# Joined parities, paired PSUM banks, fewer TensorE products and a new order of issue in a fused audio-tower kernel

### What does this kernel compute?

```python
# x: (64, 250, 64)
h = conv1d(x, cos(phases) * w_real - sin(phases) * w_imag)   # 16 taps, VALID: (64, 235, 64)
h = h + two_ssm_blocks(layernorm(h))
h = h + experts(layernorm(h))

def _ssm_block(x, ...):          # sequence length 1, so the scan is one step from state 0
    xn = _layernorm(x, lw, lb)
    xs, gate = jnp.split(xn @ iw + ib, 2, axis=-1)
    xc = _silu(xs * cw_last + cb)
    dbl = xc @ xw                # dt (16), Bm (64), Cm (64)
    dt = softplus(dt @ dw + db)
    y = dt * xc * sum(Bm * Cm) + dpar * xc
    return (y * _silu(gate)) @ ow + ob + res

def experts(x):                  # 8 experts, all computed; top 2 of the softmax weigh them
    for e in range(8):
        acc = acc + cw[:, e] * (gelu(x @ W1[e] + b1[e]) @ W2[e] + b2[e])
```

### What does the change do?

PSUM banks are declared in pairs, and the steps on both parities become one instruction over both banks. The expert bias becomes one float32r product over 48 rows (the weights' high, low and high parts against high, high and low parts of `b2`). The gate's three products per group become two, with high and low weights side by side. The state spread becomes two float32r products, of a high part copied by ScalarE and a low part from GpSimd. `by_state` writes to PSUM in place. Tap weights are built on 128 partitions, and some loads are issued from ScalarE. The loop of steps is replaced by a written-out order for fill and drain, and a loop of four chunks.

```diff
-        bank = [ctx.enter_context(nc.psum_tensor(f"bank{i}", [128, 512], F32)) for i in range(8)]
+        head, ring, hid, ysum = banks("head", 1), [banks("ring0", 2), banks("ring1", 2)], banks("hid", 2), banks("ysum", 1)
...
+        def both(a):
+            return a[:, :].rearrange("d (h w) -> d h w", h=2)
...
             def cw_in(e, c):
+                landed, free = held(16 * (c + 1)), held(2 * E * c - 2 * (E - 1 - e))
                 if e == 0:
-                    sp.wait_ge(cw_rows_in, 16 * (c + 1))
+                    sp.wait_ge(cw_rows_in, landed)
+                if not first(c):
+                    sp.wait_ge(prod_ready, free)
...
+            def gated(l, c):
+                pool.wait_ge(xc_ready[l], 2 * c + 2)
+                pool.wait_ge(sg_ready[l], 2 * c + 2)
+                pool.tensor_tensor(u0[l][:, :], xc[l][:, :], u0[l][:, :], ALU.mult).then_inc(u0_ready[l], 2)
+
+            def states_lo(l, c):
+                pool.wait_ge(bch_ready[l], c + 1)
+                reuse(pool, spread_done[l], 2 * c)
+                pool.tensor_tensor(bcl[l][:, :], bcp[l][:, :], bch[l][:, :].bitcast(F32), ALU.subtract)\
+                    .then_inc(bcl_ready[l], 1)
...
+            def weight_halves(c):
+                act.wait_ge(cwT_done, c + 1)
+                reuse(act, b2_done, c)
+                act.copy(cwH[:, :], HID[1][0:3 * EP, 0:W]).then_inc(cwH_ready, 1)
+
+            def states_hi(l, c):
+                act.wait_ge(bcp_ready[l], c + 1)
+                reuse(act, spread_done[l], 2 * c)
+                act.copy(bch[l][:, :], bcp[l][:, :]).then_inc(bch_ready[l], 1)
...
-            def gelu(e, h, c):
-                act.wait_ge(hid_done, 2 * E * c + 2 * e + h + 1)
+            def gelu(e, c):
+                act.wait_ge(hid_done, 2 * E * c + 2 * e + 2)
                 if e >= NGL or not first(c):
                     act.wait_ge(y_done, E * c + (e - NGL + 1))
-                act.activation(gl[e % NGL][:, half(h)], HID[h][:, 0:W], ACT.Gelu,
-                               bias=b1c[:, e:e + 1]).then_inc(gelu_done, 1)
+                act.activation(both(gl[e % NGL]), hid[:, :, 0:W], ACT.Gelu, bias=b1c[:, e:e + 1]).then_inc(gelu_done, 2)
...
+            def tap_weights():
+                dve.wait_ge(sin_ready, 1)
+                dve.wait_ge(real_in, 16 * len(real_loads))
+                link(dve.tensor_tensor(wk[:, 1:KH + 1, :], by_tap(wr_s), angle(0), ALU.mult))
+                dve.wait_ge(imag_in, 16 * len(imag_loads))
+                link(dve.tensor_tensor(wk2[:, :, :], by_tap(wi_s), angle(1), ALU.mult))
+                dve.tensor_tensor(wk[:, 1:KH + 1, :], wk[:, 1:KH + 1, :], wk2[:, :, :], ALU.subtract).then_inc(wk_ready, 1)
...
+            def by_state(l, c):
+                dve.wait_ge(spread_done[l], 2 * c + 2)
+                dve.wait_ge(dt_ready[l], 2 * c + 2)
+                dve.tensor_tensor(ring[l][:, :, 0:W], ring[l][:, :, 0:W], both(dt[l]), ALU.mult).then_inc(dbc_ready[l], 2)
...
+                dve.tensor_tensor(cwq[:, :, 4, :], weight, picked, ALU.mult).then_inc(cw_part, 1)
+                dve.tensor_tensor(cwq[:, :, 0, :].bitcast(F32R), weight, picked, ALU.mult).then_inc(cw_part, 1)
+                dve.tensor_tensor(cwq[:, :, 2, :].bitcast(F32R), weight, picked, ALU.mult).then_inc(cw_part, 1)
+                dve.wait_ge(cw_part, 3 * c + 3)
+                dve.tensor_tensor(cwq[:, :, 1, :].bitcast(F32R), cwq[:, :, 4, :], cwq[:, :, 0, :], ALU.subtract)\
+                    .then_inc(cw_ready, 1)
...
+            def product(e, c):
+                dve.wait_ge(gelu_done, 2 * E * c + 2 * e + 2)
                 dve.wait_ge(cwb_in[e], 16 * (c + 1))
+                dve.tensor_tensor(both(gl[e % NGL]), both(gl[e % NGL]), cwb[:, e, :, :], ALU.mult).then_inc(prod_ready, 2)
...
             def spread_states(l, h, c):
-                pe.wait_ge(bcp_ready[l], c + 1)
+                pe.wait_ge(bcl_ready[l], c + 1)
                 pe.wait_ge(dt_ready[l], 2 * c + h + 1)
-                pe.matmul(RING[l][h][:, 0:W], ones[rows(h), :], bcp[l][rows(h), :], start=True, stop=True)\
+                pe.matmul(RING[l][h][:, 0:W], onesr[rows(h), :], bch[l][rows(h), :], start=True, stop=False)
+                pe.matmul(RING[l][h][:, 0:W], onesr[rows(h), :], bcl[l][rows(h), :], start=False, stop=True)\
                     .then_inc(spread_done[l], 1)
...
                 for g in range(G):
-                    for n, (v, w) in enumerate(((ah, gwh), (ah, gwl), (al, gwh))):
-                        mm = pe.matmul(HID[0][0:U, g * EP:(g + 1) * EP], v[2][:, cols(g)],
-                                       w[:, :, :].rearrange("d p e -> d (p e)"), start=(n == 0), stop=(n == 2))
+                    for n, (v, w) in enumerate(((ah, gwc), (al, gwz))):
+                        mm = pe.matmul(HID[0][0:U, g * 2 * EP:(g + 1) * 2 * EP], v[2][:, cols(g)],
+                                       w[:, :, :, :].rearrange("d s p e -> d (s p e)"), start=(n == 0), stop=(n == 1))
...
             def expert_bias(c):
-                pe.wait_ge(cwT_ready, c + 1)
+                pe.wait_ge(cwH_ready, c + 1)
                 reuse(pe, acc_ready, c)
-                pe.matmul(YB[:, 0:W], b2z[:, :, :].rearrange("k p d -> k (p d)"), cwT[:, :], start=True, stop=False)\
-                    .then_inc(b2_done, 1)
+                pe.matmul(YB[:, 0:W], b2r[:, :], cwH[:, :], start=True, stop=False).then_inc(b2_done, 1)
...
-            run_steps(pe, step, 4)
+            tap_blocks(0)
+            transpose_x(0)
+            tap_blocks(1)
+            tap_blocks(2)
+            conv(0, 0)
+            conv(1, 0)
...
+            with pe.Fori(3, 7) as i:
+                spread_states(1, 1, i + 1)
+                conv(2, i + 3)
+                spread_states(0, 0, i + 2)
+                hidden(1, i)
+                spread_states(0, 1, i + 2)
...
```

More of the change, by code:

```diff
@@ new lines, in _ @@
+            cw_in(5, 2)
+            store(1)
+            load(6)
+            cw_in(6, 2)
+            cw_in(7, 2)
+            cw_out(3)
+            keep_c(5)
+            cw_in(0, 3)
+            keep_h2(3)
+            store(2)
+            cw_in(1, 3)
+            cw_in(2, 3)
+            cw_in(3, 3)
+            cw_in(4, 3)
+            cw_in(5, 3)
+            cw_in(6, 3)
+            cw_in(7, 3)
+            load(7)
+            keep_c(6)
+            with sp.Fori(3, 7) as i:
+                keep_h2(i + 1)
+                load(i + 5)
+                cw_out(i + 1)
+                cw_in(0, i + 1)
+                cw_in(1, i + 1)
+                cw_in(2, i + 1)
+                store(i)
+                cw_in(3, i + 1)
+                cw_in(4, i + 1)
+                cw_in(5, i + 1)
+                cw_in(6, i + 1)
+                cw_in(7, i + 1)
+                keep_c(i + 4)
@@ new lines, in _ @@
+            ln_rows(0, 0)
+            gated(0, 0)
+            states_lo(0, 0)
+            outer_rows(1)
+            ln_rows(0, 1)
+            ln_rows(1, 0)
+            gated(1, 0)
+            gated(0, 1)
+            states_lo(1, 0)
+            residual(0)
+            states_lo(0, 1)
+            outer_rows(2)
+            ln_rows(2, 0)
+            ln_rows(0, 2)
+            ln_rows(1, 1)
+            gated(0, 2)
+            gated(1, 1)
+            residual(1)
+            states_lo(0, 2)
@@ new lines, in _ @@
+            states_lo(1, 1)
+            outer_rows(3)
+            ln_rows(0, 3)
+            ln_rows(1, 2)
+            ln_rows(2, 1)
+            gated(0, 3)
+            states_lo(0, 3)
+            residual(2)
+            states_lo(1, 2)
+            gated(1, 2)
+            ln_rows(0, 4)
+            outer_rows(4)
+            ln_rows(1, 3)
+            ln_rows(2, 2)
+            states_lo(0, 4)
+            states_lo(1, 3)
+            residual(3)
+            gated(1, 3)
+            gated(0, 4)
@@ new lines, in _ @@
+            ln_rows(2, 3)
+            ln_rows(0, 5)
+            outer_rows(5)
+            with pool.Fori(4, 8) as i:
+                ln_rows(1, i)
+                gated(1, i)
+                gated(0, i + 1)
+                residual(i)
+                states_lo(1, i)
+                states_lo(0, i + 1)
+                outer_rows(i + 2)
+                ln_rows(0, i + 2)
+                ln_rows(2, i)
+            ln_rows(1, 8)
+            residual(8)
+            gated(0, 9)
+            gated(1, 8)
@@ new lines, in _ @@
+            states_lo(1, 8)
+            states_lo(0, 9)
+            ln_rows(0, 10)
+            outer_rows(10)
+            ln_rows(1, 9)
+            ln_rows(2, 8)
+            residual(9)
+            gated(1, 9)
+            states_lo(0, 10)
+            gated(0, 10)
+            states_lo(1, 9)
+            ln_rows(0, 11)
+            outer_rows(11)
+            ln_rows(1, 10)
+            ln_rows(2, 9)
+            residual(10)
+            gated(0, 11)
+            states_lo(1, 10)
+            states_lo(0, 11)
@@ new lines, in _ @@
```

(259 more changed lines are left out.)

1956 lines of the change are left out of this document (1629 added, 327 removed).

### What did one profiled run look like?

One profiled execution on the slowest core, in us unless ns is written; L12 is line 12 of the kernel. 1 busy time (PEld: TensorE's weight loads), 2 busy tenths in 40 slices (PEclk: granted clock), 3 DMA queues, 4 the chain that ended last, 5 costly groups with the idle time before them and its releaser, 6 DMA issues.

```text
span 777.4 us, 13476 instructions
## 1 busy us (share of the span) xinstructions
PE 702.1 (90%) x4017; PEld 412.5 (53%) x4017; DVE 579.6 (75%) x1134; ACT 479.5 (62%) x778; POOL 214.2 (28%) x167
## 2 busy tenths in 40 slices
PE   2685889999999999999999999999999999988866
PEld 1554455655655555655555555555555556454432
DVE  3234558889697887879797887878797887898644
ACT  2053547676667576667667666767667676776544
POOL 3113233324242331214242332313242322403100
PEclk9786989999999999999999999999999999999978
DMA  5000003325160705234160706143160706051633
GB/s 112 21 14 27 0 26 92 124 70 184 35 217 25 225 1 170 81 108 143 41 210 25 226 0 195 56 119 132 46 205 25 226 6 228 5 205 47 214 127 112
DMA packets 59520, 80.17 MB, mean 103 GB/s; under 512 B 5172, under 2 KB 59368, under 8 KB 59496
## 3 DMA queue, kind: packets, MB, share of 16 engines
q1 hardware_dynamic: 59496, 79.88, 32.0%
HBM read 67.80 MB, written 4.33 MB: 93 GB/s over the span
## 4 chain that ended last, share of the span: by engine, by line
PE 76%; issue 8%; DVE 7%; ACT 5%; POOL 3%; DMA 1%; ACTq 0%; SPq 0%; DVEq 0%; POOLq 0%
PE bank L1050 13%; PE bank L939 13%; PE bank L1042 12%; PE bank L974 6%; PE bank L988 6%; PE bank L982 6%; PE bank L951 5%; PE bank L1001 3%; ACT gl L548 2%; PE bank L1017 2%; POOL lnr L435 2%; PE bank L1031 2%; PE bank L960 2%; PE bank L1006 1%; DVE al L715 1%
## 5 line engine op out<-in xcount | busy, mean ns | idle before, releaser
L548 ACT ACTIVATE gl<-bank,vcol 128x472 f32<-128x472 f32 x256 | 154.9, 651 | 107.0 <-PE bank L1042 87.6
L824 DVE TENSOR_TENSOR gl<-gl,cwb 128x472 f32<-128x472 f32 x256 | 167.9, 684 | 18.6 <-DMA cwb<-cw_rows 12.6
L435 POOL TENSOR_TENSOR lnr<-lnve,nhalf 118x8 f32<-118x8 f32 x48 | 87.2, 1825 | 294.0 <-DVE lnve L699 244.4
L1050 PE MATMUL bank<-gl,w2s 128*64 128x472 f32 x512 | 126.2, 576 | 0.0
L445 POOL TENSOR_TENSOR u<-xc,u 128x472 f32<-128x472 f32 x64 | 74.3, 1189 | 185.7 <-ACT u L515 185.7
L1042 PE MATMUL bank<-ah,w1h 64*128 64x472 f32 x256 | 63.4, 491 | 21.9 <-ACT gl L548 18.9
L1042 PEld LDWEIGHTS bank<-ah,w1h 64*128 64x128 f32 x256 | 24.4, 187 | 84.4 <-ACT gl L548 63.8
L1050 PEld LDWEIGHTS bank<-gl,w2s 128*64 128x64 f32 x512 | 33.8, 136 | 58.6 <-issue 47.3
L515 ACT ACTIVATE u<-bank,bias_g 128x472 f32<-128x472 f32 x64 | 38.2, 651 | 34.4 <-PE bank L974 34.4
L744 DVE TENSOR_TENSOR dt<-bank,dt 128x472 f32<-128x472 f32 x64 | 40.0, 646 | 24.0 <-PE bank L994 21.9
L982 PE MATMUL bank<-xc,xpw 128*64 128x472 f32 x256 | 56.1, 560 | 0.9 <-ACT u L515 0.7
(11 more groups left out here) (137 smaller groups left out, 1312.5 us busy)
## 6 DMA issues: line engine op xcount, KB each, us to landing
cwb<-cw_rows SPq DMA_DIRECT2D x128, 472.0 KB, 7.7
xs<-in_x_dram SPq DMA_DIRECT2D x16, 250.0 KB
cfd<-cf SPq DMA_DIRECT2D x16, 236.0 KB, 2.2
h2d<-h SPq DMA_DIRECT2D x16, 236.0 KB, 2.3
out_dram<-acc SPq DMA_DIRECT2D x16, 234.0 KB
w1f<-in_L_ffn_W_dram SPq DMA_DIRECT2D x2, 256.0 KB
cw_rows<-cwT SPq DMA_DIRECT2D x16, 29.5 KB, 1.6
wr_s<-in_L_tok_w_real_dram SPq DMA_DIRECT2D x1, 256.0 KB, 4.2
```

The costliest lines, as they stand in the source:

```text
L435: pool.tensor_tensor(lnr[:, i, :], lnve[:, i, :], nhalf[:, :], ALU.pow).then_inc(ln_r[i], 1)
L548: act.activation(gl[e % NGL][:, half(h)], HID[h][:, 0:W], ACT.Gelu, bias=b1c[:, e:e + 1]).then_inc(gelu_done, 1)
L824: dve.tensor_tensor(gl[e % NGL][:, half(h)], gl[e % NGL][:, half(h)], cwb[:, e, h, :], ALU.mult)\
L1050: mm = pe.matmul(YB[rows(p), 0:W], w2s[:, e, :], gl[e % NGL][:, half(p)], start=False, stop=(e == E - 1))
```

### What were the times without the change?

| | |
|---|---|
| time, median of 3 | 779.74 us |
| profiled execution | 779.23 us |
| its span | 777.4 us, 13476 instructions |
| PE (TensorE) busy | 702.1 us (90%), 4017 instructions |
| DVE (VectorE) busy | 579.6 us (75%) |
| ACT (ScalarE) busy | 479.5 us (62%) |
| POOL (GpSimd) busy | 214.2 us (28%) |
| chain that ended last | PE 76%, issue 8%, DVE 7%, ACT 5%, POOL 3%, DMA 1% |
| largest wait of PE | 18.9 us for `gl` from L548 |

### Did it help?

The edit hardly moved the run time (+0.49%).

The changed kernel takes 783.12 us (median of 7, 781.9 to 785.26) against 779.74 us (median of 7). The ratio is 1.0049, with a 95% interval of 1.0034 to 1.0064: slower by 0.5%, where 730 us was forecast.

The account below looks back on a forecast made before the run. The prediction took TensorE to bound the kernel, at 44 us per chunk. From 780 us it took 32 for TensorE work and 18 for fill, drain and the middle's order, giving 730 us, range 708 to 750.

Parts of the forecast that it names:

- 32 us of TensorE work removed: TensorE over sixteen chunks: cheaper bias, gate and state spread together save 2.0 us per chunk, 32 us in all.
- only TensorE's work or its 1.3 us of idle time per chunk moves the steady pace: Steady chunks of 44 us: TensorE, busy 427.4 of 440 us, was claimed to set the pace.
- the three terms: TensorE's savings per chunk: expert bias 0.8 us, gate 1.0, state spread about 0.2, together 2.0.
- The bias was to give 13 us: Expert bias on TensorE: one float32r product costs 0.25 us instead of 1.05, saving 0.8 us per chunk.
- The gate was to give 1.0 us per chunk: Gate on TensorE: eight products of twice the width replace twelve, each 0.25 us, saving 1.0 us per chunk.
- The spread was to give 3 us: State spread on TensorE: eight float32r products take 1.5 to 2.0 us against 1.85, saving about 0.2 per chunk.
- The clock was taken as given: TensorE over ten chunks, 200 to 640 us: taken to run at the full granted clock.
- Joining saves fixed costs on engines with slack; I count nothing: Joining both parities on ScalarE, VectorE and GpSimd: saves fixed costs on engines with slack, counted as nothing.
- The 10 us for fill and drain and the 8 for the middle's order: Fill and drain: tap weights, load queues and own order save 10 us; the middle's hand-placed order about 8.
- The feared rival: Spread: TensorE stands 2 us for each of two per chunk, 64 us more, 794 us; chance of slower 0.04.

### Why was the prediction wrong?

The forecast was 730 us, from 32 us of TensorE work removed and 18 us from a better order of fill, drain and middle. Measured were 783.1 us against 779.7.

**The main cause.** Most of the work went, but the time it freed was spent waiting or at half clock. TensorE's work at full clock, rebuilt from the records (each matmul's length less the tail that the next one overlaps), fell by 27.8 us, from 626.5 to 598.7; its idle time rose by 17.5 us, and what it lost at half clock rose by 16.4. Only the middle gained: from the end of the first chunk to that of the eighth the changed kernel is 20.3 us shorter. The fill gave back 7.5 us of it, nearly all at half clock, the chunks written out behind the loop 12.4 us, and the drain 6.4 us.

**The step that failed: "only TensorE's work or its 1.3 us of idle time per chunk moves the steady pace".** I read it from a busy share of 97%. That share counts each record with the tail that the next one overlaps; without the tails TensorE is occupied for 38.8 of the 43.5 us of a chunk, so that it stands for 4.7 us and not for 1.3. Two pairs of kernels show at full clock what work was worth. With the order of steps of the kernel before (the old order) and nothing joined, a chunk takes 43.5 us with the old products and 43.2 with the three cheaper ones: of 1.1 us of work removed, 0.3 came through (788.1 and 789.4 us in all). And with only the float32 spread put back into the changed kernel, 0.8 us more work per chunk in the loop and 14 us in all, the loop still took 42.1 us per chunk (783.8 us in all). These totals alone would prove less, since in both pairs the kernel with more work lost 11 to 15 us less to half clock. That the loop of the changed kernel is 1.4 us per chunk shorter than before needed its new order: the same operations in the old order take 43.7 us per chunk.

A trace of the kernel with the old order and the cheaper products shows how the gain went. From the first to the second expert's hidden product and on to the gate, TensorE's own list sets the pace, and the cheaper bias saved 0.6 us there (0.98 to 0.41), of which 0.3 was lost again before the next wait ended. The gate itself took 0.75 us in place of 1.15. In the kernel before, TensorE's own list filled the way from the gate to the first hidden product, 14.5 us. Now that product waits for the chain through VectorE and ScalarE that ends in the new copy of the weights' halves, and starts 14.9 us after the gate's end, so the 0.4 us of the gate were lost. The cheaper gate itself adds a step of 0.24 us at the head of this chain, where VectorE sums the high and low halves of the logits. The spread stands beside the Gelu of that expert, where TensorE has time to spare. One try to shorten the chain did not settle it: with GpSimd's product `gated` moved away from VectorE's gate steps the period stayed at 43.1 to 43.2 us (797.4 us in all), but `gated` then ran beside the clamp, on the same chain, which took 1.40 us in place of 0.41.

**The sizes of the three terms.** The sum of 32 us came near the 28 that went, but by luck, as its terms missed in opposite directions. The bias was to give 13 us; put back alone, in the old order, it was worth 9 us of work. The gate was to give 1.0 us per chunk and gave 0.4 (1.15 to 0.75 us): each record had been priced at its length of 0.25 us, while twelve of them follow each other within 1.15. The spread was to give 3 us, and put back alone in the changed kernel it was worth 14.

**The clock was taken as given.** I left the granted clock out of the sum. The stretches at half of full speed, 1.2 in place of 2.4 GHz, add up to 50.5 us before and 86.5 after. A stretch of 3.4 us made a chunk of the same instructions 44.3 us long in place of 43.2, and one of 10.2 us made 48.3 of 43.5. In the changed kernel they stand in the fill, behind the loop (at 530 us, after TensorE stood for 1.7 us up to 527, and at 557) and in the drain, where TensorE has gaps of 1 to 5 us. The Trainium skill, "TensorE: Matmul & The Clock Gate", in its section "Terms", puts the penalty at about the throttled time times one minus the ratio of the clocks; for 36 us more that is an estimate of 18 us. The trace agrees nearly, with 16.4 us, since TensorE was idle for a small part of those stretches.

**"Joining saves fixed costs on engines with slack; I count nothing".** It had to be counted as a loss. The savings are real (Gelu 1.05 us in place of twice 0.65), but one parity no longer runs ahead of the other. With every joined instruction split again the kernel took 774.3 us in place of 783.1, and in the order of the kernel before 789.4 in place of 800.1. With only Gelu and the experts' product split in that order it took 806.6, so these two pay there and the joined state-space steps cost. The first chunk ended at 179.4 us joined, at 165.8 split and at 171.9 before the change; of the 13.6 us between joined and split about half is TensorE's idle time (7.0 us) and half the clock (7.7 us).

**The 10 us for fill and drain and the 8 for the middle's order.** The written-out order did gain: 17 us against the looped lists with the same operations (783.1 against 800.1). It lost part of it behind its loop: with the loop's own list kept to the end the kernel took 778.3 us. Fill and drain gave nothing: the fill, joined, is 7.5 us later and the drain 6.4 us longer. TensorE's wait for the first tap weights was 14.9 us after and 14.0 before, so that work on twice the partitions brought nothing there.

**The feared rival,** TensorE standing 2 us before each spread for the copy and the subtraction, did not happen: TensorE waited for the subtraction's result once, for 1.1 us, and with that chain gone the time was the same.

**What stays open.** With all three products put back and the old order kept, the rest of the change still costs 9.5 us (788.1 against 778.6), outside the middle; which part of it was not isolated. That the chain ending in the new copy holds the middle is read from the trace; no run had that chain shorter. What brings a half-clock stretch is not settled either: a middle that was busy for 41.2 of 43.7 us per chunk had none, one busy for 41.4 of 43.5 had several, and putting the bias back, more work, made them more, at 806.0 us. That idle gaps bring them was only argued, from where they stand.

### What carries over to other kernels?

Before you count work removed from the busiest engine as time, find what each next instruction waits for once the work is gone; a share of 97% may hide short waits between matmuls. Price a matmul by the distance to the next one's start, not by the length of its record. Put one removed piece back alone: if the period at full clock does not move, that engine is not the bound there. When you move an instruction out of the way of one step, look at which step it stands beside afterwards. Join two instructions where their consumer needs both anyway (here Gelu), and keep them apart in a chain across engines where the second half follows the first, above all in fill and drain. Read the granted clock by chunk, not over the whole span, since a change of order can lose at half clock what it gained in work.

### What did the runs show of the hardware?

Steps of VectorE with two inputs from SBUF stretch beside GpSimd's products. While `gated` runs, from 329.08 us for 4.63 us, a step of 118x64 takes 0.86 to 1.11 us that takes 0.22 otherwise, and reductions of one input between them keep 0.22:

```profile
329.24 1.10 DVE L891 SCALAR_TENSOR_TENSOR lg<-lhot,lsh 118x64 f32<-118x64 f32 x1
330.38 0.22 DVE L893 TENSOR_REDUCE lmx<-lg 118x8 f32<-118x64 f32 x1
330.63 0.86 DVE L894 TENSOR_TENSOR leq<-lg,lmx 118x64 f32<-118x64 f32 x1
```

With `gated` moved away all of them took 0.22 us, and the clamp beside which it then ran, a step with one input from SBUF of 128x472, took 1.40 us in place of 0.40. The Trainium skill, "GPSIMD Engine Reference", in its section "1. Specifications", names this sharing of the SBUF interface for VectorE's steps with two SBUF inputs, and for these steps the trace agrees.

The half-clock stretches lasted from 3.4 to 24 us, and they could begin in a loop that had run at full clock for seven chunks (from 112 to 433 us in the kernel with the cheaper products, the old order and nothing joined) and then come back in every chunk.

At half clock the records of matmuls grow less than their distance: of 128 columns they are 0.42 us long and 0.21 apart, against 0.27 and 0.11 at full clock. So the tail that overlaps the next one is 0.16 to 0.17 us at full clock and 0.21 at half, and not twice as long.

The spans of ScalarE show the fixed part of an instruction: Gelu on 128x472 takes 651 ns and on 128x944 1049, so that 398 ns are for 472 more columns and some 250 are left as the fixed part.
